# Borrowing an idle tile for the coupling sums, and issuing the edge transfer at the head of its step

### Which function is being tuned?

```python
# layer 1
k = jnp.einsum('ijk,imk->ijmk', hx, hy)[0]           # filter = outer product of two 1D filters
y = jnp.fft.irfft2(jnp.fft.rfft2(x) * k_f)[..., :L, :L]
x = y + x * bias[:, None, None]
# layer 2
f1 = haar2d(x)
for i in range(2):
    f4 = jnp.einsum('bchw,oc->bohw', f1 * v[i], conv_w[i])
    acc = acc + jnp.sign(f4) * jax.nn.relu(jnp.abs(f4) - tau[i])
return haar2d(acc, inverse=True) + x
```

### What does the change do?

Two things. The sums of the couplings at the change of batch are written to the tile `turned`, which holds the turned weights of the inverse units and is empty then, where they went to `edge`; with it the coupling at `end + 7` waits for the last inverse unit of the batch before to have read `turned`, and no longer for the transfer back of n = 1. And SyncE issues the transfer of n at the head of its step, ahead of that step's other transfers, where it came after them. `couple_near` still uses `edge` and still waits for the transfer back.

```diff
         edge = sb("edge", [P, 4, 2 * CH])
         pair_sum = edge[:, 0, :].rearrange("p (b c) -> p b c", b=NBLK)
-        edge_sum = edge[0:1, :, :].rearrange("p (h a) n -> p h (a n)", h=2)
+        split_sum = turned[:, 1, 0, 0, :].rearrange("p (b c) -> p b c", b=NBLK)
+        edge_sum = turned[0:1, 0, :, :, :].rearrange("p h m n -> p h (m n)")
...
             for step in range(STEPS):
+                if step in edge_load_at:
+                    load_edge(*edge_load_at[step])
                 if step + 1 in fwd_at and fwd_at[step + 1] + 2 < N_UNITS:
                     load_x(fwd_at[step + 1] + 2)
...
                     if inv_at.get(step + lead(v)) == v:
                         load_resid(v)
-                if step in edge_load_at:
-                    load_edge(*edge_load_at[step])
                 if step in edge_back_at:
                     return_edge(*edge_back_at[step])
...
+            upper_sum = turned[0:1, 0, :, :, :].rearrange("p h m n -> p (h m n)")
...
             def couple_upper(b):
-                V.tensor_tensor(near_sum, upper[0], upper[1], ALU.add).then_inc(upper_step, 1)
+                V.tensor_tensor(upper_sum, upper[0], upper[1], ALU.add).then_inc(upper_step, 1)
                 V.tensor_tensor(upper[1], upper[0], upper[1], ALU.subtract).then_inc(upper_step, 1)
                 dve.wait_ge(upper_step, 3 * b + 2)
-                V.tensor_copy(upper[0], near_sum).then_inc(upper_step, 1)
+                V.tensor_copy(upper[0], upper_sum).then_inc(upper_step, 1)
...
                     if step == last_forward_step(b) + 7:
-                        dve.wait_ge(edge_back, 32 * (4 * b + 2))
+                        after(dve, cols_psum, b * 2 * UNITS)
                         dve.wait_ge(thresholded, b * 2 * ITEMS + ITEMS - 1)
                         couple_upper(b)
...
-                        couple(b, lambda: dve.wait_ge(thresholded, b * 2 * ITEMS + ITEMS + 1), split_step, side_step)
+                        couple(b, split_sum, lambda: dve.wait_ge(thresholded, b * 2 * ITEMS + ITEMS + 1), split_step, side_step)
```

More of the change, by code:

```diff
@@ L645, in _, with couple @@
             coarse = [coef[:, h, :, 0, :, 0] for h in range(2)]
-            def couple(b, before, steps, ready):
+            def couple(b, pair_sum, before, steps, ready):
                 before()
@@ L696, in _ @@
                         dve.wait_ge(edge_back, 32 * (4 * b + 1))
-                        couple(b, lambda: dve.wait_ge(coef_ready, (b + 1) * 2 * UNITS), coarse_step, coarse_ready)
+                        couple(b, pair_sum, lambda: dve.wait_ge(coef_ready, (b + 1) * 2 * UNITS), coarse_step, coarse_ready)
                 if step - 1 in item_at:
```

### What did one profiled run look like?

The page is one execution under the profiler, slowest core; times in us unless marked ns, Lnnn a source line. Parts: engine busy times, 40 slices in busy tenths (PEclk is TensorE's granted clock), DMA queues, the critical chain, the costliest instruction groups (busy, mean ns, idle before and its releaser), DMA issues.

```text
span 1946.7 us, 45549 instructions
## 1 busy us (share of the span) xinstructions
PE 1825.5 (94%) x16912; PEld 1690.7 (87%) x16912; DVE 1521.0 (78%) x1910; ACT 1477.3 (76%) x2564; POOL 1271.6 (65%) x772
## 2 busy tenths in 40 slices
PE   5989998899989999899998999989998999988878
PEld 4889997899979999789988999879998999977767
DVE  3435668999966768999995767799997666799988
ACT  2666777788867777788885777868896777778866
POOL 1335888866745676876783666787674577687860
PEclk9999999999999999999999999999999999988989
DMA  6998775577778888567778888757777888833447
GB/s 192 279 276 230 219 222 164 150 223 217 232 240 266 241 259 247 152 202 227 221 222 254 241 258 253 228 150 222 223 217 248 265 251 250 251 127 125 127 140 246
DMA packets 291320, 426.12 MB, mean 219 GB/s; under 512 B 25824, under 2 KB 159392, under 8 KB 291104
## 3 DMA queue, kind: packets, MB, share of 16 engines
q1 hardware_dynamic: 291104, 423.21, 71.8%
HBM read 287.67 MB, written 134.48 MB: 217 GB/s over the span
## 4 chain that ended last, share of the span: by engine, by line
PE 70%; DVE 14%; DMA 6%; issue 5%; ACT 3%; POOL 2%; SPq 1%; DVEq 0%; POOLq 0%; ACTq 0%
PE ps L459 10%; PE ps L416 10%; PE ps L407 9%; PE ps L470 9%; PE ps L429 7%; PE ps L443 6%; PE ps L406 5%; PE ps L418 5%; PE ps L478 5%; PE ps L444 5%; DVE mixed L619 3%; DMA toep_y<-taps_dram 3%; DVE mixed L626 3%; DVE cols L635 2%; DVE conv L611 1%
## 5 line engine op out<-in xcount | busy, mean ns | idle before, releaser
L730 POOL TENSOR_TENSOR rest<-conv,parts 128x512 f32<-128x512 f32 x256 | 411.4, 1607 | 456.0 <-ACT parts L512 421.6
L737 POOL TENSOR_TENSOR mixed<-mixed,t_sb 128x1024 f32<-128x1024 f32 x256 | 527.9, 2062 | 150.1 <-ACT mixed L536 148.4
L626 DVE SCALAR_TENSOR_TENSOR mixed<-mixed,signs 128x1024 f32<-128x1024 f32 x256 | 418.9, 1636 | 3.7 <-POOL mixed L737 3.6
L611 DVE SCALAR_TENSOR_TENSOR conv<-img,bias_sb,ps 128x256 f32<-128x256 f32 x512 | 222.3, 474 | 197.0 <-PE ps L418 183.5
L744 POOL TENSOR_TENSOR coef<-mixed 128x512 f32<-128x512 f32 x256 | 344.5, 1346 | 5.0 <-DVE mixed L626 5.0
L407 PE MATMUL ps<-toep_x,img 128*128 128x128 f32 x2048 | 337.0, 277 | 10.5 <-DMA toep_x<-taps_dram 6.2
L459 PE MATMUL ps<-mix,spec 64*128 64x128 f32 x4096 | 301.5, 287 | 34.0 <-DVE mixed L619 27.0
L416 PE MATMUL ps<-toep_y,rows 128*128 128x256 f32 x1024 | 312.7, 387 | 18.0 <-DVE conv L611 12.4
L619 DVE TENSOR_TENSOR mixed<-ps,v_sb 128x1024 f32<-128x1024 f32 x256 | 310.4, 1213 | 3.4 <-PE ps L459 3.4
L459 PEld LDWEIGHTS ps<-mix,spec 64*128 64x128 f32 x4096 | 253.4, 189 | 65.8 <-issue 31.9
L407 PEld LDWEIGHTS ps<-toep_x,img 128*128 128x128 f32 x2048 | 281.5, 193 | 12.8 <-issue 12.4
(11 more groups left out here) (54 smaller groups left out, 2836.7 us busy)
## 6 DMA issues: line engine op xcount, KB each, us to landing
toep_y<-taps_dram SPq DMA_DIRECT2D x256, 256.0 KB, 4.7
conv_dram<-conv SPq DMA_DIRECT2D x256, 256.0 KB, 5.3
img<-in_x SPq DMA_DIRECT2D x128, 512.0 KB, 5.6
done<-conv_dram SPq DMA_DIRECT2D x214, 256.0 KB, 5.1
out<-done SPq DMA_DIRECT2D x214, 256.0 KB, 4.8
img<-in_x SPq DMA_DIRECT2D x128, 256.0 KB, 4.3
toep_x<-taps_dram SPq DMA_DIRECT2D x128, 256.0 KB, 4.2
toep_x<-taps_dram SPq DMA_DIRECT2D x128, 128.0 KB, 3.9
```

Of the source, the lines that this page charges most:

```text
L626: V.scalar_tensor_tensor(mixed[:, k % 3, :], mixed[:, k % 3, :], 0.0, signs[:, k % 2, :], ALU.max, ALU.mult).then_inc(soft_ready, 1)
L730: G.tensor_tensor(rest[:, :], conv[:, u % 2, :, :].rearrange("p c w -> p (c w)"), parts[:, u % 2, 0, :], ALU.subtract).then_inc(rest_ready, 1)
L737: G.tensor_tensor(v, v, t_sb[:, h * ITEMS + q, :].unsqueeze(2).to_broadcast([P, 16, CH]), ALU.subtract).then_inc(diff_ready, 1)
```

### How long did it take before?

| from the profile | value |
|---|---|
| time before (median) | 1940.84 us |
| the profiled execution: its time / its span | 1948.51 us / 1946.7 us |
| TensorE matmul busy, share of the span | 1825.5 us, 94% |
| VectorE busy | 1521.0 us, 78% |
| the chain that ended last | PE 70%, DVE 14%, DMA 6%, issue 5%, ACT 3% |
| TensorE busy in 466 to 486 us (n = 2 of the first batch) | 19.65 us of 20 |
| TensorE busy in 555 to 580 us (n = 3 of the first batch) | 18.26 us of 25 |
| TensorE busy in 1018 to 1048 us (n = 3 of the second batch) | 24.71 us of 30, granted clock 0.89 |
| VectorE waited before L668 for the transfer back (`coef<-edge`) | 20.5 us in 4 |

### What did the forecast say?

TensorE bounds steady steps, VectorE the change of batch, a chain of transfers n = 3. Gains 4.5 + 3.5 + 3.5 + 0.6 + 1 = 13.1 us, against at most about 1 for later Toeplitz loads: 1940.8 - 12 = 1929 us, range 1922 to 1939.

### Faster or slower?

The kernel needs nearly the same time, 0.21% more.

| | before | after |
|---|---|---|
| time, median | 1946.03 us (20 runs, 1939.99 to 1949.99) | 1950.47 us (20 runs, 1947.48 to 1955.12) |
| ratio after to before | | 1.0021, 95% interval 1.0013 to 1.003 |
| profiled execution, span | 1946.7 us | 1949.3 us |
| TensorE busy | 1825.5 us | 1823.2 us |
| VectorE busy | 1521.0 us | 1537.6 us |

The kernel is 0.21% slower. The median of before over 20 runs is 5.2 us above that of the three runs that the forecast started from.

The account below looks back on a forecast made before the run.

Parts of the forecast that it names:

- The borrowed tile brings about nothing: Upper coupling at the change of batch: the wait removed by the other tile cost nothing; term 0.
- Waits at n = 0 and n = 2 lie in steps that TensorE fills, 1 us for all: Edge-transfer waits at n = 0 and 2: TensorE is busy 30.00 us of 30 and 19.65 of 20, gain 1 us.
- VectorE did not wait at n = 1: Edge transfer of n = 1, at the change of batch: no wait of VectorE there.
- At n = 3 the gain is 4.5, 3.5 and 3.5 us: Edge transfer of n = 3 issued some 4.8 us earlier: 4.5 us in the first batch, 3.5 in second and third.
- the 0.6 of the last batch: Last batch: the wait for the edge transfer is small, gain 0.6 us at most.
- The rival that I named: SyncE waits at step heads, holding other transfers; TensorE starves about 1.5 us at 16 places: 1953 us; chance of slower 0.06.

### Why was the prediction wrong?

The forecast was 1929 us, 0.6% faster; the kernel became 0.21% slower (ratio 1.0021, 1.0013 to 1.003), 1950.47 us against 1946.03. There are four edge transfers for each batch: n = 0 shortly before the batch's last forward unit, n = 1 at the change of batch, n = 2 some 24 steps and n = 3 some 37 steps after that unit. The change issues each of them at the head of its step, ahead of that step's other transfers, and it moves some sums of the couplings to a tile that is idle then.

**The main cause.** The early transfer of n = 2 takes away a wait of VectorE of 1.2 to 3.0 us, and that wait was worth more than it cost. Without it VectorE's combination of the edge rows runs at the same time as GpSimd's operations and takes 2.5 us in place of 0.55 in the first batch, and the steps that follow, up to the last item, lock into a pattern in which VectorE and GpSimd slow each other. There VectorE's subtraction of the low part takes 1.55 us, where it takes 1.15 in the short pattern and 0.67 when GpSimd is idle; the threshold product takes 2.1 us in both patterns. VectorE's work comes to 6.64 us for each step and bounds it, where TensorE needs 6.46. With a pause of 1.3 us or more ahead of the combination VectorE catches up (one step takes it 5.93 us) and then needs 6.29 us, less than TensorE. A stretch of 13 steps from n = 2 on takes 85.5 us in the long pattern and 81.9 in the short one; before, one batch of three had the long one in the trace, after, all three.

This was shown so: with only the transfer of n = 2 issued early the kernel took 1955.06 us, 0.45% more than before; with the whole change and that one transfer late it took 1939.73, 0.26% less than before; with the whole change and a pause of VectorE at n = 2 that has no transfer in it, 1938.72, 0.33% less than before. The clock does not explain this: the mean granted clock was 0.985 with the whole change, 0.984 with that transfer late, 0.985 with the pause, and 1.00 in every stretch of n = 2. That GpSimd's work is what keeps VectorE long there is borne out by one execution with one sum of GpSimd halved: VectorE's two operations fell to 0.68 and 1.22 us and the long stretches were gone, with no pause and no change to VectorE. That execution changed the amount of GpSimd's work and its timing together, so it does not tell the two apart.

The operations that grow read both inputs from SBUF, and those that read one from PSUM keep 1.21, 0.85 and 0.67 us in either pattern. The Trainium skill, "SBUF — State Buffer", section "Who interferes with whom", says that a VectorE instruction with two SBUF inputs contends with a GpSimd instruction that reads SBUF. By that rule, the trace agrees on which operations grow. The Trainium skill, "SBUF — State Buffer", section "SBUF: two separate sides", says that whichever of the two starts first gets the shared ports for its whole instruction. With that the trace agrees in part. With the sum halved, VectorE's threshold product started 0.19 us ahead of GpSimd's subtraction and kept 1.22 us, and GpSimd's took 2.04. But in the slow pattern GpSimd's sum starts first (499.33 us, VectorE's subtraction 500.04) and still takes 1.73 us, where it takes 1.27 in the short stretches of before. So there both sides are longer, and not only the one that came second.

**"The borrowed tile brings about nothing": right.** With the tile changed and all transfers issued late as before, the ratio was 0.9997 (0.9985 to 1.0009).

**"Waits at n = 0 and n = 2 lie in steps that TensorE fills, 1 us for all": the step that failed.** For n = 0 it held: the stretch around it took 196.75 us before and after. For n = 2 I looked at TensorE's share (19.65 us of 20) and concluded that the wait was hidden, so that its removal was worth little. I did not look at how the operations next to the wait would run without it. The signs were in the trace of before: its second batch had a wait of 1.18 us only, and there VectorE was busy 30.00 us of 30 in the steps behind; and its combination operations took 0.28 us in one place and 1.11 in another. Busy times of before in the second batch, behind n = 2 (total, then PE, PEld, DVE, ACT, POOL, granted clock, DMA share, GB/s):

```profile
970.00:1000.00 30.00, 29.57 (x280) 27.36 (x278) 30.00 (x32) 25.83 (x48) 26.85 (x14) 1.00 0.72 223
```

The forecast also says that VectorE did not wait at n = 1; it waited 0.64 us there once, in the third batch, which changes nothing.

**"At n = 3 the gain is 4.5, 3.5 and 3.5 us": right in kind, far too large.** With only this transfer early the kernel took 1940.06 us, ratio 0.9977 (0.9962 to 0.9992), by the ratio 4.5 us less than before and not 12.1, the forecast's terms for n = 3 with the 0.6 of the last batch. In the trace of after the stretches with n = 3 are 1.2, 0.8 and 3.1 us shorter. VectorE's rows of after in the first batch, where before had 4.96 us idle and then 0.28 and 0.27 us of work:

```profile
561.81 1.23 DVE L659 TENSOR_TENSOR edge<-edge 26x128 f32<-26x128 f32 x1
562.97 1.35 DVE L660 TENSOR_TENSOR edge<-edge 26x128 f32<-26x128 f32 x1
...
573.20 0.68 DVE L670 TENSOR_TENSOR edge<-coef 1x512 f32<-1x512 f32 x1 [6.29 <-DMA coef<-edge]
```

and TensorE's idle times there:

```profile
564.73 0.49 PE L407 MATMUL ps<-toep_x,img 128*128 128x128 f32 x2 [2.34 <-DMA img<-in_x]
...
575.68 0.70 PE L479 MATMUL ps<-cols,inv_blk 128*128 128x512 f32 x2 [2.83 <-DVE done L643]
```

Of the 5.0 us, 2.0 came back as longer combination operations and 0.6 in the wait for the transfer back (6.29 us, 5.72 before). TensorE waited 2.34 us for an image, a transfer that VectorE's convolution result of the step before releases; SyncE issued it 0.03 us after that result, in both traces. TensorE started on it 5.97 us after the image was issued (564.73 - 558.76), and in the trace of before 5.98 us after, with a wait of 1.09 us. So TensorE had less to take up here than I counted.

The forecast also left the granted clock out of this stretch, though it had been 0.89 around n = 3 of the second batch before. Busy times and clock of after around n = 3 of the three batches (the third last number is the clock):

```profile
561.00:597.00 36.00, 30.08 (x262) 27.73 (x261) 21.06 (x33) 18.46 (x35) 9.00 (x7) 0.95 0.84 259
1025.00:1061.00 36.00, 29.97 (x261) 27.70 (x260) 20.56 (x33) 18.77 (x35) 8.44 (x7) 0.95 0.81 253
1490.00:1524.00 34.00, 28.79 (x262) 26.52 (x260) 20.32 (x33) 19.17 (x36) 8.21 (x8) 1.00 0.85 279
```

The batch at full clock is the one that gained 3.1 us. Four traces with GpSimd's full work have the transfer of n = 3 early, in twelve stretches. Of the six at a clock of 1.00 five took 33.5 to 33.9 us and one 35.65; the six at 0.91 to 0.95 took 35.4 to 36.7. With the late transfer the only stretch at 1.00 took 37.17, and the eight at 0.91 to 0.95 took 36.3 to 38.6. So the early transfer gave most where the clock stayed full, some 3.3 us against that one stretch, and about 1 us where it was lower. Why the clock fell in some batches stays open.

**The base.** The forecast began at 1940.84 us, the median of three runs; twenty runs give 1946.03. A fourth part of the miss of 21.5 us is that.

**The rival that I named**, SyncE held up at the head of its steps, did not happen: TensorE's waits for images grew from 6.5 to 10.7 us and those for the second Toeplitz load from 5.1 to 5.9, where that rival needed 24 us, and with n = 3 early alone the kernel was faster.

### What carries over to other kernels?

A wait that seems hidden behind the busiest engine can be what keeps two other engines out of each other's way; before taking it away, read the duration of the same operation at several places of the trace. If it comes in two sizes (0.67 and 1.55 us here), find what runs beside the long one, and work out the step of that engine with all operations at their long size: where that is over the step of the bound engine, the kernel can lock into it. When one edit moves several transfers, try each alone; here one gave 0.23% and another took 0.45%, and the whole change without that one gave 0.26%. And read the granted clock of a stretch before taking its length for the effect of an edit.

### What did the runs show of the hardware?

- The loop of several engines has two stable step lengths for the same work, 6.46 and 6.64 us, and a pause of VectorE went with which one came: 1.18 us or less led to the long one in 8 places of 8, 1.30 us or more to the short one in 13 of 13.
- GpSimd's work can cost time though GpSimd is not the busiest engine. Halving one of its sums (1.28 to 0.73 us in an item, 256 items) took 153 us off its busy time (1306.2 to 1152.9) and took the kernel from about 1949 to 1906.07 us, in one execution, though GpSimd had been busy only 67% of the span; the gain lay at the changes of batch and in the inverse units of the last batch too, and not only in the steps discussed here.
- One sum of 1 x 512 elements took VectorE 2.37 us at the change of batch, beside a GpSimd operation, and 0.68 us at n = 3, where GpSimd was idle.
